# Fc1 of a spectral-convolution kernel: from float32 blocks with per-block weights to one float32r pass over split stacks

## The chip, the cores and the metric

One Trainium2 chip, all 8 cores. The input has 32 images of 8 channels and 256 x 256 pixels; each core takes 4 images and runs them one after the other, with no traffic between cores. The metric is the device time in microseconds of the slowest core.

## The reference, cut to what matters

Two residual layers follow a group normalisation each. The first is a masked 3x3 convolution with 32 hidden channels. The second is a Fourier layer network in 4 groups of 10 channels, and its last two lines are what this change is about:

```python
for i in range(4):
    h1 = _spectral_conv(h, sp_w1[i], sp_w2[i])
    h2 = _gconv1x1(h, w_w[i], w_b[i])
    h = h1 + h2
    if i < 3:
        h = _gswish(h, betas[i])
h = _gswish(_gconv1x1(h, fc1_w, fc1_b), betas[3])   # per group: 10 -> 128 channels
return _gconv1x1(h, fc2_w, fc2_b)                   # per group: 128 -> 2 channels
```

So fc1 makes, for every pixel and each of 4 groups, 128 hidden values from 10 channels; a Silu follows (the factors of the swish are folded into the weights); fc2 makes 2 output channels per group from the 128.

## The kernel before, in words

The program is written engine by engine, with semaphores between them; the order of each engine is the order of its code. `image(i)` stands once on each engine. Per image there are a convolution stage, a first transform, four spectral layers (`pixels(lay)` on TensorE, with the pixel values left in `hmem`), and the fc stage, which this change rewrites.

**Layout.** An image's rows are cut in four strips of 64 (partitions 32r to 32r+31 of SBUF, r = 0 to 3). In each strip a partition holds one of 10 channels of one of NBLK = 3 row blocks, interleaved (partition 3*channel + block), and partition 30 and 31 hold ones for the bias. A *unit* u (PU = 11 of them) is two image rows of every block: `unit(u)` is 128 partitions x 4 groups x 512 pixels of `hmem`. A unit holds 3 blocks k x 4 groups g = BLOCKS = 12 products p, and an image FFP = 128 products (the last unit's third block is outside of the image). Each product has four *tiles*, one for each strip: 128 hidden channels x 512 pixels, one PSUM bank.

**fc1 (L766).** For product p, four matmuls, one for each strip, on four row tiles of the array: 32 partitions of the unit times a 32 x 128 weight. As all three blocks lie in the same 32 partitions, the weight is one of three (`block_w`), with zeros where the partition belongs to another block. These three weights are built once by VectorE (`weights_of_blocks`, L1173), kept in memory (`blockw_d`) and loaded again for each image over `single` (L455). Operands are float32.

**Silu (L857).** ScalarE takes each product in two instructions: the first tile (one bank, 128x512), then the other three (three banks, 128x1536), and writes them to one of four buffers (`act(p)`).

**fc2 (L777).** Four matmuls per product, on four column tiles: 128 hidden channels x 32 outputs, over the Silu's output. Two products make a *batch* m (BATCHES = 64 per image); a batch is summed in one PSUM bank, which is one of the banks that fc1 left (`fc_bank`, `sum_bank`), and VectorE adds it to the residual in `xo` (L1227), once per batch.

**Order.** TensorE (L790): fc1 of product 2m, fc1 of product 2m+1, then fc2 of the two products before, each with its waits on the Silu. VectorE, besides the sums, does statistics of the next image (L982) and, in the last eight batches, prepares its operands. SP (SyncE) issues the loads of the next image (`load`), paced by `s_silu`; the result's `store`, in three pieces of units, four DMAs of 8 partitions at a time; and `residual`. Ahead of the stage, in the last spectral layer, ScalarE and VectorE take each unit out of PSUM, two banks each (L856, L1218).

## Time and profile before

| | |
|---|---|
| three timed runs | 2038.89 us median (2035.78 to 2052.0) |
| the profiled execution | 2030.28 us |
| its span on the slowest core (core 4) | 2028.5 us; the others 2021.9 to 2028.5 us |
| TensorE | 1947.9 us busy, 96% |
| ScalarE | 1341.0 us busy, 66% |
| VectorE | 924.6 us busy, 46% |
| granted TensorE clock, mean | 0.992 |

The profiled execution took 2030.28 us, 1.8 us more than its span (the launch around it) and 8.6 us less than the median of the timed runs. PE is TensorE, PEld its weight loads, DVE VectorE, ACT ScalarE, SPq the queue that issues DMAs. A float32 matmul of the program is two MATMUL records in the trace, so L770's x4096 are 2048 matmuls (512 per image) and L781's the same. The core's time divides in four images; the fc stages run from 290 to 547 us, 781 to 1038, 1272 to 1529 and 1763 to 2020, rounded.

### The profile page before, as it was taken

The numbers are of one execution on the slowest core, as the hardware profiler recorded it, in microseconds if no ns is written. First come the engines' busy times: TensorE is split into PE (matmuls) and PEld (weight loads), VectorE is DVE, ScalarE is ACT, GpSimd is POOL, SyncE is SP. The second block draws the span as 40 slices with busy tenths as digits, with TensorE's granted clock in tenths as the row PEclk, the third lists the DMA queues.
The fourth block names the chain that finished last, engine by engine and source line by source line (L and its number), as shares of the span: only waits on it lengthen the run. The fifth ranks groups of instructions, "written<-read, shape, count | busy, mean of one in ns | idle before, by whom it ended". The sixth has DMA issues, their size and how long they took to land.

```text
span 2028.5 us, 66131 instructions; the slowest of 8 cores (2021.9 to 2028.5 us)
## 1 busy us (share of the span) xinstructions
PE 1947.9 (96%) x30788; PEld 778.7 (38%) x30788; DVE 924.6 (46%) x1265; ACT 1341.0 (66%) x1317; POOL 48.1 (2%) x55
## 2 busy tenths in 40 slices
PE   4799999999999999999999999999999999999998
PEld 1355542222245553222224556222223555522222
DVE  6777741222357773122156776222226677511111
ACT  1144449999824347999964443999993444499997
POOL 6100000000000000000000000000000000000000
PEclk9799999999999999999999999999999999999999
DMA  8211121221041011132123111013204111101000
GB/s 213 76 43 28 27 49 35 57 54 28 20 113 32 17 35 30 45 68 39 18 52 85 27 28 50 20 45 71 23 15 100 39 27 27 49 1 19 9 17 11
DMA packets 64267, 88.42 MB, mean 44 GB/s; under 512 B 10896, under 2 KB 60016, under 8 KB 61808
## 3 DMA queue, kind: packets, MB, share of 16 engines
q1 hardware_dynamic: 59817, 78.20, 16.7%
q10 hardware_dynamic: 4175, 5.98, 1.0%
q8 instruction: 242, 3.96, 0.9%
q14 instruction: 33, 0.27, 0.1%
HBM read 66.51 MB, written 17.63 MB: 41 GB/s over the span
## 4 chain that ended last, share of the span: by engine, by line
PE 90%; DVE 3%; ACT 3%; DVEq 1%; issue 1%; ACTq 0%; POOL 0%
PE PS L770 26%; PE PS L781 23%; PE PS L707 9%; PE PS L715 8%; PE PS L660 7%; PE PS L593 5%; PE PS L533 4%; PE PS L622 2%; PE PS L543 1%; ACT hmem L854 1%; PE PS L678 1%; PE PS L638 1%; PE PS L643 1%; ACT work L861 1%; DVEq L1152 0%
## 5 line engine op out<-in xcount | busy, mean ns | idle before, releaser
L861 ACT ACTIVATE work<-PS 128x512 f32<-128x512 f32 x608 | 575.4, 1028 | 43.1 <-PE PS L770 43.1
L770 PE MATMUL PS<-hmem,single 32*128 32x512 f32 x4096 | 567.1, 637 | 6.7 <-ACT work L861 4.4
L770 PEld LDWEIGHTS PS<-hmem,single 32*128 32x128 f32 x4096 | 167.3, 183 | 406.5 <-ACT work L861 114.9
L781 PE MATMUL PS<-work,f2w 128*32 128x512 f32 x2432 | 297.4, 599 | 0.0
L854 ACT ACTIVATE hmem<-PS 128x2048 f32<-128x2048 f32 x132 | 248.0, 1879 | 60.0 <-PE PS L715 44.0
L835 ACT ACTIVATE gst<-PS 128x264 f32<-128x264 f32 x80 | 29.6, 424 | 376.1 <-PE PS L638 191.1
L1227 DVE SCALAR_TENSOR_TENSOR work<-PS,work 128x512 f32<-128x512 f32 x132 | 91.3, 692 | 396.8 <-PE PS L781 396.8
L1140 DVE STREAM_TRANSPOSE work<-hmem 128x2048 f32<-128x2048 f32 x108 | 238.3, 2274 | 46.4 <-ACT hmem L854 46.4
L861 ACT ACTIVATE gst<-PS 128x512 f32<-128x512 f32 (+1 forms) x256 | 249.3, 1037 | 0.0
L715 PE MATMUL PS<-late,gst 24*128 24x256 f32 x2816 | 185.7, 396 | 0.3 <-issue 0.3
L715 PEld LDWEIGHTS PS<-late,gst 24*128 24x128 f32 x2816 | 131.4, 185 | 97.4 <-issue 76.5
L1227 DVE SCALAR_TENSOR_TENSOR wspec<-PS,wspec 128x512 f32<-128x512 f32 x80 | 55.3, 692 | 245.9 <-PE PS L781 245.9
L861 ACT ACTIVATE hmem<-PS 128x512 f32<-128x512 f32 (+1 forms) x160 | 155.1, 1021 | 14.1 <-PE PS L770 14.1
L707 PE MATMUL PS<-hmem,mix 30*32 30x512 f32 x4224 | 156.2, 601 | 7.2 <-DVE gst L1131 4.0
L660 PE MATMUL PS<-work,late 32*24 32x512 f32 (+1 forms) x3840 | 146.3, 550 | 0.8 <-issue 0.8
L781 PEld LDWEIGHTS PS<-work,f2w 128*32 128x32 f32 x2432 | 61.0, 109 | 210.1 <-issue 76.6
L781 PE MATMUL PS<-gst,f2w 128*32 128x512 f32 x1024 | 133.3, 592 | 0.0
L843 ACT ACTIVATE hmem<-PS,early 128x1536 f32<-128x1536 f32 x32 | 49.3, 1542 | 118.5 <-PE PS L533 118.5
L533 PE MATMUL PS<-work,early 32*64 32x510 f32 (+1 forms) x1536 | 100.0, 625 | 12.8 <-DVEq L1060 9.6
L660 PEld LDWEIGHTS PS<-work,late 32*24 32x24 f32 x3840 | 79.0, 96 | 43.4 <-issue 17.1
L781 PE MATMUL PS<-hmem,f2w 128*32 128x512 f32 x640 | 85.2, 605 | 3.5 <-ACT gst L861 3.5
L593 PE MATMUL PS<-work,late 128*32 128x120 f32 x2816 | 84.3, 271 | 0.8 <-DVE work L873 0.7
(145 smaller groups left out, 1393.0 us busy)
## 6 DMA issues: line engine op xcount, KB each, us to landing
work<-in_x SPq DMA_DIRECT2D x161, 128.0 KB, 2.5
wspec<-in_spec_w SPq DMA_DIRECT2D x96, 90.0 KB, 2.1
hmem<-x_d SPq DMA_DIRECT2D x16, 528.0 KB
x_d<-work SPq DMA_DIRECT2D x64, 128.0 KB, 3.0
wspec<-in_spec_w SPq DMA_DIRECT2D x96, 60.0 KB, 2.1
single<-blockw_d SPq DMA_DIRECT2D x4, 768.0 KB, 4.8
work<-x_d SPq DMA_DIRECT2D x48, 64.0 KB
wspec<-x_d SPq DMA_DIRECT2D x48, 64.0 KB
```

Of the source, the lines that this page charges most:

```text
L533: mm = nc.tensor.matmul(to[:, :, lo:hi], c1w[32 * r:32 * r + 32, dx, :], rows[32 * r:32 * r + 32, 2 * u:2 * u + 2, lo + dx - 1:hi + dx - 1 ...
L593: mm = nc.tensor.matmul(to, sums[:, pick, :], by[:, :, t:WID:2, :, s], start=begin, stop=end, tile_position=(0, p), skip_group_check=True)
L660: mm = nc.tensor.matmul(to, fcol[32 * r:32 * r + 32, b, :], part[32 * r:32 * r + 32, :, :, b, :], start=b == 0, stop=b == 7, tile_position ...
L707: mm = nc.tensor.matmul(PS[32 * s:32 * s + 32, at + r, :], w, src, start=first, stop=not first, tile_position=(32 * r, 32 * s), skip_group ...
L715: mm = nc.tensor.matmul(PS[:, at + r, y * W:y * W + W], gst[32 * r:32 * r + MODES, 2 * u + y, :, :].rearrange("p s o -> p (s o)"), invc[32 ...
L770: mm = nc.tensor.matmul(PS[:, fc_bank(p, r), :], block_w[32 * r:32 * r + 32, k, g, :], unit(u)[32 * r:32 * r + 32, g, :], start=True, stop ...
L781: mm = nc.tensor.matmul(PS[32 * c:32 * c + 32, bank, :], f2w[:, k, g, :], act(p)[:, c, :], start=first, stop=not first, tile_position=(0, ...
L843: nc.scalar.activation(hid[u % 2][:, 0:512 * RELU_SPLIT], PS[:, bank:bank + RELU_SPLIT, :].rearrange("p a b -> p (a b)"), ACT.Relu, bias=c ...
L854: nc.scalar.activation(unit(u), PS[:, at:at + 4, :], ACT.Silu).then_inc(s_hrow, 1)
L861: nc.scalar.activation(act(p)[:, strips, :], PS[:, bank:bank + (3 if rest else 1), :], ACT.Silu).then_inc(s_silu, 1)
L1140: V.transpose(to, unit(u)).then_inc(s_tr, 1)
L1227: V.scalar_tensor_tensor(rows, PS[:, sum_bank(m), :], f2b[:, 0:1] if nth == 0 else 0.0, rows, ALU.add, ALU.add).then_inc(s_fo, 1)
```

## The change

- **Layout.** `unit(u)` becomes 2048 contiguous elements per partition.
- **Stacks.** For each unit and block, a *stack* of 128 x 2048 elements is made (`STACKS` = 32 per image, 16 tiles each): in every strip, 10 partitions with the high part of the block's channels, 10 with the low part, 10 with the high part again, and the two rows of ones. High part: VectorE copies the unit to float32r (`split`), and subtracts it from the unit, which leaves the low part in the unit. `shuffle` picks the block's 10 high rows three times (two STREAM_SHUFFLE of 128x1024). SP then overwrites the middle 10 rows by the low ones, with four DMAs of 10 partitions x 8 KB from SBUF to SBUF (`lows`), a strip each. `rounded` copies the whole stack onto itself as float32r. Four slots hold stacks; `lows` and `shuffle` work two stacks ahead, `rounded` one.
- **Weights.** One 128 x 4 x 128 weight in float32r (`f1w`), high rows over the first two thirds, low rows over the last, built once (`split_weights`). `block_w`, its copy in memory and its load per image are gone.
- **fc1** is one float32r matmul per tile, into a ring of seven banks, in groups of 4 and 3 tiles in turn (`GROUPS`, `NG` = 147 per image). **ScalarE** runs one Silu per group, over 4 and 3 banks. **TensorE** issues fc1 two groups ahead of the Silu, then fc2 of each product whose four tiles are complete.
- **fc2** is float32 as before, but sums the 12 products of a whole unit in the eighth bank. VectorE adds it once per unit; the first fc2 of a unit waits for that.
- In the last layer's pixels ScalarE takes three banks and VectorE one, and VectorE does the first unit's split, the first shuffles and the first rounding between them.
- The next image's loads start a unit later (`PACED_FROM` 2), its statistics one batch later.

```diff
@@ inverse banks, helpers @@
-        def fc_bank(p, r):
-            return 4 * (p % 2) + r if r else 4 * (p % 4 in (1, 2))
...
-        def unit(u):
-            return hmem[:, :].rearrange("p (s z) -> p s z", s=4)[:, :, u * ROW2:u * ROW2 + ROW2]
+        SUM_BANK = 7
+        def group_with(tile):
+            return 2 * (tile // 7) + (tile % 7 >= 4)
+        def act_of_group(q):
+            return (acts[:, 0:2048], acts[:, 2048:4096], single[:, :], spare)[q % 4].rearrange("p (s z) -> p s z", s=4)
+        def unit(u, mem=hmem):
+            return mem[:, 2048 * u:2048 * u + 2048].rearrange("p (s z) -> p s z", s=4)
+        def high(u):
+            if u >= 3:
+                return unit(u % 2)
+            return xt[:, 2048 * (u % 2):2048 * (u % 2) + 2048].rearrange("p (s z) -> p s z", s=4)
+        def stack(n, h=hmem, w=work):
...
@@ SP @@
-                sp_.dma_start(single[:, 0:NBLK * FCW1], blockw_d[:, :]).then_inc(s_blockw, 16)
                 residual(0)
                 residual(1)
+                def lows(n):
+                    u, k = divmod(n, NBLK)
+                    sp_.wait_ge(s_shuffled, i * STACKS + (n + 1))
+                    for c in range(4):
+                        sp_.dma_start(stack(n)[32 * c + WID:32 * c + 2 * WID], unit(u)[32 * c + k:32 * c + 3 * WID:NBLK]
+                                      ).then_inc(s_stack[n % SLOTS], 16)
+                for n in range(2):
+                    lows(n)
                 for u in range(PU):
                     for k in range(NBLK):
+                        if NBLK * u + k + 2 < STACKS:
+                            lows(NBLK * u + k + 2)
@@ TensorE @@
+                def fc1(q):
+                    first, count = GROUPS[q]
+                    for tile in range(first, first + count):
+                        n, g, r = tile // (4 * G), tile // 4 % G, tile % 4
+                        if tile % (4 * G) == 0:
+                            pe.wait_ge(s_round, i * STACKS + (n + 1))
+                        mm = nc.tensor.matmul(PS[:, tile % 7, :], f1w[32 * r:32 * r + 32, g, :],
+                                              stack(n, hmem_r, work_r)[32 * r:32 * r + 32, g, :],
                                               start=True, stop=True, tile_position=(32 * r, 0))
+                    mm.then_inc(s_fc1, 1)
...
+                for q in range(NG):
+                    pe.wait_ge(s_silu, i * NG + (q + 1))
+                    if q + 2 < NG:
+                        fc1(q + 2)
+                    first, count = GROUPS[q]
+                    for p in range(first // 4, (first + count) // 4):
+                        fc2(p)
@@ ScalarE @@
-                for s in range(2 * FFP):
...
+                for q in range(NG):
+                    act_.wait_ge(s_fc1, i * NG + (q + 1))
+                    first, count = GROUPS[q]
+                    nc.scalar.activation(act_of_group(q)[:, 0:count, :], PS[:, first % 7:first % 7 + count, :],
                                          ACT.Silu).then_inc(s_silu, 1)
@@ VectorE @@
+            def split(i, u, strips=slice(0, 4)):
+                V.tensor_copy(high(u)[:, strips, :].bitcast(F32R), unit(u)[:, strips, :])
+                V.drain()
+                V.tensor_tensor(unit(u)[:, strips, :], unit(u)[:, strips, :], high(u)[:, strips, :], ALU.subtract)
+                V.drain()
+            def shuffle(i, n, half=None):
+                u, k = divmod(n, NBLK)
+                for part in (0, 1) if half is None else (half,):
+                    strips = slice(2 * part, 2 * part + 2)
+                    V.stream_shuffle(stack(n)[:, strips, :], high(u)[:, strips, :], [NBLK * (q % WID) + k for q in range(3 * WID)] + [30, 31])
+                if half != 0:
+                    V.drain().then_inc(s_shuffled, 1)
+            def rounded(i, n):
+                dve.wait_ge(s_stack[n % SLOTS], 64 * (i * (STACKS // SLOTS) + (n // SLOTS + 1)))
+                V.tensor_copy(stack(n, hmem_r, work_r), stack(n)).then_inc(s_round, 1)
...
+                rounded(i, 1)
+                shuffle(i, 2)
                 for m in range(1, BATCHES + 1):
                     dve.wait_ge(s_fc2, i * BATCHES + m)
+                    if m % (BLOCKS // 2) == 0 or m == BATCHES:
...
+                        V.scalar_tensor_tensor(rows, PS[:, SUM_BANK, :], f2b[:, 0:1], rows, ALU.add, ALU.add)
+                        V.drain().then_inc(s_fo, 1)
+                    if m % 2 == 0 and m // 2 + 1 < STACKS:
+                        rounded(i, m // 2 + 1)
+                    if m % 2 == 0 and m // 2 + 2 < STACKS:
+                        shuffle(i, m // 2 + 2)
+                    if m % (BLOCKS // 2) == 1 and m // (BLOCKS // 2) + 1 < PU:
+                        split(i, m // (BLOCKS // 2) + 1)
```

How instructions stand on two engines. First VectorE, at the start of an image's fc stage, in the kernel before: L1218 takes the last layer's pixels out of PSUM, L1227 adds a batch's sum.

```order
L1131 COPY gst<-PS 128x4x22x3 [waits inverse_rows]
L1218 COPY hmem<-PS 128x2x512 [waits unit_summed] x11
L1227 SCALAR_TENSOR_TENSOR work<-PS,late,work 128x512 [waits fc2_done,residual0_loaded]
L1227 SCALAR_TENSOR_TENSOR work<-PS,work 128x512 [waits fc2_done] x5
L1227 SCALAR_TENSOR_TENSOR work<-PS,late,work 128x512 [waits fc2_done]
```

The same place after the change: L1263 takes the last unit out of PSUM, L1225 is `rounded` (the stacks' slots are seen as stacks_in_work), L1218 `shuffle`, L1208 and L1210 `split`, L1283 the sum of a unit.

```order
L1263 COPY hmem<-PS 128x512 [waits unit_summed]
L1225 CAST stacks_in_work<-work 128x2048 [waits stack1_loaded]
L1218 STREAM_SHUFFLE work<-work 128x1024 x2
L1208 CAST work<-hmem 128x2048 [waits fc2_done]
L1210 TENSOR_TENSOR hmem<-hmem,work 128x2048
L1225 CAST stacks_in_work<-work 128x2048 [waits stack2_loaded,fc2_done]
L1218 STREAM_SHUFFLE work<-work 128x1024 x2
L1225 CAST stacks_in_work<-work 128x2048 [waits stack3_loaded,fc2_done]
L1218 STREAM_SHUFFLE work<-work 128x1024 x2
L1283 SCALAR_TENSOR_TENSOR work<-PS,late,work 128x512 [waits residual0_loaded,fc2_done]
```

Where sums alone stood, VectorE now rounds one stack, which waits for that stack's DMAs (stack2_loaded is the semaphore of its slot), and only then shuffles the next one, whose DMAs can start after that.

SP at the same place, before: L455 loads the blocks' weights, L440 the residual, L372 the next image.

```order
L423 DMA wspec<-in_spec_w 32x3x240
L455 DMA single<-blockw_d 128x1536 [waits fc_weights_of_blocks_stored,modes_mixed]
L440 DMA work<-x_d 8x2048 x12
L440 DMA wspec<-x_d 8x2048 x12
L372 DMA work<-in_x 128x1x256 [waits silu_done] x16
```

And after, where L458 is the residual, L479 is `lows` and L393 loads the next image:

```order
L441 DMA wspec<-in_spec_w 32x3x240
L458 DMA work<-x_d 8x2048 [waits modes_mixed]
L458 DMA work<-x_d 8x2048 x11
L458 DMA wspec<-x_d 8x2048 x12
L479 DMA work<-hmem 10x2048 [waits stack_shuffled]
L479 DMA work<-hmem 10x2048 x3
L479 DMA work<-hmem 10x2048 [waits stack_shuffled]
L479 DMA work<-hmem 10x2048 x3
```

The weights' load has gone, and four DMAs for each stack, which wait for its shuffle, have come into the same queue as the next image's loads.

## Rows read from the trace of the kernel before

**Rows 1.** Stages: busy time by engine, granted clock (PEclk), DMA share, GB/s.

```profile
core 4: us, PE busy (x) PEld busy (x) DVE busy (x) ACT busy (x) POOL busy (x), PEclk, DMA share, GB/s
263.00:277.00 14.00, 11.17 (x205) 5.87 (x204) 4.90 (x4) 4.10 (x4) 0.00 (x0) 0.90 0.52 108
290.00:547.00 257.00, 254.66 (x2044) 68.30 (x2036) 60.17 (x98) 242.05 (x257) 0.86 (x1) 1.00 0.16 34
398.00:406.00 8.00, 8.00 (x68) 2.14 (x64) 2.08 (x3) 7.54 (x9) 0.00 (x0) 1.00 0.46 91
```

**Rows 2.** The chain of work that ended last, 398 to 406.4 us: start, us, what.

```profile
398.31 2.20 PE PS L770 x16
400.51 1.85 PE PS L781 x16
402.36 2.09 PE PS L770 x16
404.45 1.85 PE PS L781 x16
```

**Rows 3.** Instructions in order of time, 402.2 to 406.3 us: start, us, what.

```profile
402.29 2.16 PE L770 MATMUL PS<-hmem,single 32*128 32x512 f32 x16
...
403.45 3.77 ACT L861 ACTIVATE work<-PS 128x512 f32<-128x512 f32 x4 [0.28 <-PE PS L770]
```

**Rows 4.** ScalarE by line and shape: xcount, busy, mean ns.

```profile
L861 ACT ACTIVATE work<-PS 128x1536 f32<-128x1536 f32 x304 | 442.5, 1456 | 0.0
L854 ACT ACTIVATE hmem<-PS 128x2048 f32<-128x2048 f32 x132 | 248.0, 1879 | 60.0 <-PE PS L715 44.0 <-PE PS L707 16.0
...
L861 ACT ACTIVATE work<-PS 128x512 f32<-128x512 f32 x304 | 182.5, 600 | 43.1 <-PE PS L770 43.1
```

**Rows 5.** VectorE by line and shape: xcount, busy, mean ns.

```profile
L1140 DVE STREAM_TRANSPOSE work<-hmem 128x2048 f32<-128x2048 f32 x108 | 238.3, 2274 | 46.4 <-ACT hmem L854 46.4
...
L873 DVE TENSOR_TENSOR work<-wspec,work 128x480 f32<-128x480 f32 x120 | 69.3, 652 | 1.0
...
L1218 DVE COPY hmem<-PS 128x1024 f32<-128x1024 f32 x44 | 53.9, 1225 | 49.0 <-PE PS L715 28.6 <-PE PS L707 20.4
...
L1063 DVE STREAM_TRANSPOSE work<-work 128x512 f32<-128x512 f32 x32 | 22.5, 702 | 0.5
...
L1115 DVE TENSOR_TENSOR work<-work,biasn 128x40 f32<-128x40 f32 x16 | 3.6, 228 | 1.3
...
L1176 DVE STREAM_SHUFFLE single<-hmem 128x512 f32<-128x512 f32 x3 | 2.0, 725 | 0.0
...
L1179 DVE TENSOR_SCALAR single<-single,early 128x512 f32<-128x512 f32 x3 | 1.3, 480 | 0.1
...
L925 DVE TENSOR_SCALAR mix<-hmem,fscale 128x32 f32<-128x32 f32 x2 | 0.4, 238 | 0.1
```

**Rows 6.** The DMA queue of SP, 1855 to 1885 us.

```profile
1863.23 9.12 SPq L450 DMA_DIRECT2D out_x<-work  x12
1874.73 4.00 SPq L440 DMA_DIRECT2D work<-x_d  x12
```

**Rows 7.** Waits of SP, 1860 to 1880 us: total, times, longest.

```profile
SPq L440 <- DMA out_x<-work: 2.4, 1, 2.4
```

**Rows 8.** DMA issues: count, KB each, median us from issue to landing.

```profile
work<-in_x SPq DMA_DIRECT2D x161, 128.0 KB, 2.5
...
wspec<-in_spec_w SPq DMA_DIRECT2D x96, 60.0 KB, 2.1
```

**Rows 9.** The DMA queue of SP, 402 to 420 us.

```profile
409.95 1.50 SPq L440 DMA_DIRECT2D work<-x_d  x4
```

**Rows 10.** Stretches of 2 us, columns as in rows 1.

```profile
66.00:68.00 2.00, 0.37 (x8) 0.27 (x16) 1.80 (x4) 1.07 (x1) 0.00 (x0) 1.00 0.00 0
...
270.00:272.00 2.00, 0.19 (x6) 0.00 (x0) 0.00 (x0) 0.00 (x0) 0.00 (x0) 1.00 0.46 86
272.00:274.00 2.00, 0.97 (x34) 0.65 (x34) 0.00 (x0) 0.00 (x0) 0.00 (x0) 1.00 0.51 123
274.00:276.00 2.00, 2.00 (x35) 0.32 (x17) 1.23 (x1) 1.02 (x1) 0.00 (x0) 0.54 0.56 139
```

More of the change, by code:

```diff
@@ L8 @@
 F32 = mybir.dt.float32
+F32R = mybir.dt.float32r
 ACT = mybir.ActivationFunctionType
@@ L145, in split_signs @@
     row = np.arange(128) % 32
-    for k in range(NBLK):
-        inside[:, 8 + k] = (row < NBLK * WID) & (row % NBLK == k) | (row == NBLK * WID)
+    inside[:, 8] = (row // WID == 2) | (row == 31)
+    inside[:, 9] = 1.0 - 2.0 * inside[:, 8]
     for r in range(4):
@@ L207, in program @@
         WORK = 18432
+        with nc.sbuf_tensor("stacks_in_work", [128, WORK], F32R) as work_r:
+            pass
         work = sb("work", [128, WORK])
@@ L1203, in image @@
                 if i == 0:
-                    weights_of_blocks()
+                    split_weights()
                 for lay in range(LAYERS - 1):
@@ L1217, in image @@
                     at = pixel_bank(LAYERS - 1, u)
[L1218 to L1229 removed]
+                    V.tensor_copy(unit(u)[:, 3:4], PS[:, at + 3:at + 4, :]).then_inc(s_hlast, 1)
@@ new lines, in image @@
+                    if 1 <= u <= 4:
+                        dve.wait_ge(s_hrow, i * (4 * PU) + (3 * PU + 1))
+                        V.drain()
+                        split(i, 0, slice(u - 1, u))
+                    elif 5 <= u <= 8:
+                        shuffle(i, *divmod(u - 5, 2))
+                    elif u == 9:
+                        rounded(i, 0)
+                rounded(i, 1)
+                shuffle(i, 2)
+                for m in range(1, BATCHES + 1):
+                    dve.wait_ge(s_fc2, i * BATCHES + m)
+                    if m % (BLOCKS // 2) == 0 or m == BATCHES:
+                        u = (m - 1) // (BLOCKS // 2)
+                        q = sum(u >= b for _, b in PIECES)
+                        a = PIECES[q][0]
+                        if u == a:
+                            dve.wait_ge(s_xr[q % 2], i * sum(OUTS[q % 2::2]) + sum(OUTS[q % 2:q + 1:2]))
+                        rows = xo[q % 2][:, (u - a) * ROW2:(u - a) * ROW2 + ROW2]
+                        V.scalar_tensor_tensor(rows, PS[:, SUM_BANK, :], f2b[:, 0:1], rows, ALU.add, ALU.add)
[6 more added lines that the diff above has]
+                        split(i, m // (BLOCKS // 2) + 1)
```

134 lines of the change are left out of this document (52 added, 82 removed).

## The prediction, made before the changed kernel was run

> **What bounds the kernel now.** I read the page's head first (TensorE 96% busy, ScalarE 66%), then the stages, the chain of waits, and last the prices of single instructions. The fc stage of an image, 290 to 547 us, takes 257 us, with TensorE busy 254.7 and ScalarE 242.1 of them, at the full clock of 2.4 GHz [rows 1]. Four such stages are 1028 of the 2028 us, and the change touches little else. Inside, the chain is TensorE alone: 2.20 us of fc1 and 1.85 of fc2, then 2.09 and 1.85, so a batch of two products takes 4.0 us, and 64 of them 256 [rows 2]. ScalarE is close behind. A batch's four Silus would last 2 x (0.600 + 1.456) = 4.11 us by their means [rows 4], but four of them end after 3.77 us [rows 3]: back to back each overlaps the one before by 0.11 us, (4.11 - 3.77) / 3. VectorE is nearly idle here, 60 of 257 us, and the DMA engines are busy 16% of the time [rows 1]. So the stage has two tight engines and two slack ones, and the change moves work from the tight to the slack.
>
> **What the change takes from TensorE.** fc1's 16 records of a batch become 8. A record is issued each 0.135 us now (2.16 us for 16 [rows 3]). Of the new one the trace shows nothing. It can't be slower than one of the two records that it replaces, 0.135 us, and half of that, 0.07, is my lower bound. A stack is 16 tiles, two batches: fc2 2 x 1.85 = 3.7 us and fc1 16 x 0.07 to 0.135 = 1.1 to 2.2, together 4.8 to 5.9 us, where two batches take 8.0 now. I take 5.9; nothing below depends on which. If the clock stood at 1.2 GHz, it would be 9.6 to 11.8.
>
> **What it takes from ScalarE.** A pair of groups is 7 tiles: 2048 elements at 1.879 us and 1536 at 1.456 [rows 4], less the overlap twice, 3.11 us. Sixteen tiles cost 3.11 x 16 / 7 = 7.11 us, and 32 stacks 227.5. The next Silu's input is always there, as fc1 runs two groups ahead and TensorE has 1.2 us free in each stack. If VectorE and the DMAs kept up, ScalarE would set the stage at about 229 us, 28 less than now.
>
> **What it adds to VectorE.** Per stack:
> - `shuffle`, two STREAM_SHUFFLE of 128x1024. One of 128x512 takes 0.725 us; the transpose, which costs the same at 512 (0.702), grows by (2274 - 702) / 1536 = 1.02 ns an element [rows 5]. So 0.725 + 0.52 = 1.25, twice 2.5 us.
> - `rounded`, a copy of 128x2048 inside SBUF to float32r. The trace has none. The cheapest neighbour is L1179, 480 ns for 512 against L925's 238 for 32: 0.50 ns an element, so 1.25 us. The dearest is the copy out of PSUM, 1.225 for 1024, so 2.3 us [rows 5]. I take 1.3, as L1179 too stays in SBUF with one source, and keep 2.3 for the range.
> - `split`, once in three stacks: such a copy, 1.3, and a subtraction, 0.652 + 1568 x 0.96 ns = 2.2 us (the slope from 652 at 480 and 228 at 40 [rows 5]), 3.5 in all. Against this the sums fall from 6 to 1 per unit.
>
> A stack costs VectorE 2.5 + 1.3 + 3.5 / 3 + 0.3 for the sum = 5.3 us, and with statistics 6. That is under 7.11. By busy time VectorE fits.
>
> **The term that decides: the order of rounding, shuffling and DMAs.** The order on VectorE is round stack n+1, shuffle n+2, and at the next stack: round n+2, shuffle n+3. Rounding n+2 waits for the DMAs of n+2, which start after its shuffle. Behind that waiting copy everything on VectorE stands still, the shuffle of n+3 first of all. So at most one stack's DMAs are under way, and a stack can't take less than
>
> round 1.3 + shuffle 2.5 + two semaphores and a drain 0.2 + D,
>
> where D is the time from the issue of the first of the four DMAs to the landing of the last. A split (3.5 us) lies within D and costs nothing as long as D is longer. So a stack takes 4.0 + D, and the stage is bound by this and not by ScalarE once D is over 3.1.
>
> D has no row of its own: no DMA of the program goes from SBUF to SBUF. The neighbours:
> - A single DMA lands after 2.1 to 2.5 us [rows 8]. Four issues on SP take 1.5 us [rows 9], so the last starts 1.1 after the first. 2.1 + 1.1 = 3.2 is the least that I can see.
> - The result's stores have the same shape: four DMAs at a time, a strip each, 8 partitions of 8 KB. Twelve of them, issued from 1863.23, have landed at 1874.73, when SP's wait of 2.4 us for them ends [rows 6, 7]: 11.5 us. Less 2.1 of latency that is 0.78 us for each, so four take 2.1 + 3.1 = 5.2. With 10 rows for 8, if that counts, 6.0.
> - In the stretch from 263 to 277 us only the residual's loads run, 8 partitions of 8 KB each. They move 108 GB/s [rows 1]. Four DMAs of 80 KB at this rate are 3.0 us, plus 2.1: 5.1.
>
> I take D = 5.5, between the two for stores; it has loads of the next image beside it in the same queue. The range is 3.2 to 6.2. A stack then takes 9.5 us against 8.0 now.
>
> The Trainium skill bears on this on two pages, which disagree here. "SBUF — State Buffer", section "Door 1: The DMA port swizzle", says that groups of four partitions share one of 16 ports, which together carry 435 GB/s. The stack's rows 12 to 15 are such a group, so four rows of 8 KB would take 1.2 us at 27 GB/s, and four DMAs in turn 4.8; by it D would be 6.9 with the 2.1 above, and the whole 2189 + 30 x 4 x 1.4 = 2357. That speaks against this change more strongly than the stores' rows do, and the trace of before, 0.78 us for a DMA with two such groups, does not bear it out fully. The other page is named with the first rival.
>
> **The sum.** The first two stacks are made ready under the last layer's pixels. Rounding stack 2 starts 1.3 + 2.5 + 0.1 + 5.5 = 9.4 us after the stage's start, rounding stack 31 at 9.4 + 29 x 9.5 = 285. Then come the copy, 1.3, the last 16 tiles at ScalarE's pace, 7.1, and the last fc2, 1.4: 295 us. That is 38 more than 257, and 152 for four images. The other edits are small. In the last layer ScalarE's 1536 elements (1.46 us) and VectorE's copy with a quarter split (about 1.9) both fit in the 2.1 us of a unit. The weights' load per image was hidden. Building them once gets some 2 us shorter. So 2030.3 + 152 - 2 = 2180 for an execution like the profiled one, and with the 8.6 us by which the median of the timed runs stands above it, **2189 us**.
>
> **Rivals.**
> - *The DMAs land soon, and ScalarE sets the pace (0.28).* For it: 3.2 us is possible by the rows, and neither end of these DMAs is in memory outside of the core, where all rows of D have one. Against it: four issues alone take 1.5 us, and both rows with several such DMAs say over 5. At D = 3.1 the stage is 229 us, 28 less, and the whole 2039 - 112 = 1927. At D = 3.7 it is 29 x 7.7 + 7.6 + 9.8 = 241, the whole 1973. The skill's "DMA: Bandwidth & Descriptors", section "Anatomy of one DMA — SWDGE (gpsimd) path", has about 2.0 us plus the bytes at 436 GB/s; 320 KB would then land after 2.7 us, which is this rival at its best, 1927.
> - *It evens out (0.09).* Round, shuffle and D add up to 8.2 us: (295 - 257) / 30 = 1.27 less than in my forecast, so D = 4.2. Within 0.17 us of that the total stays within 1%: 2019 to 2059.
> - *The copy to float32r runs at one element a cycle (0.09).* 2.3 us for 1.3: each of 30 rounds gets 1.0 us longer, 120 in all: about 2309. Slower from D = 3.2 on, whatever else holds. For it is only that the trace shows no copy that changes type.
> - *TensorE's clock falls (0.07).* TensorE would be idle 3.6 of 9.5 us. The trace shows the fall from 2.4 to 1.2 GHz at 274, after a stretch with 1.16 us busy in 4, and no fall after 0.37 busy in 2 at 66 us [rows 10]. At 1.2 GHz TensorE needs 9.6 to 11.8 us for a stack; if it stayed there, the stage would take up to 32 x 11.8 = 378 us. But then it is fully busy, and a busy stretch brings the clock back. Half the time low gives 0.5 to 1 us a stack over my forecast at most: about 2280.
>
> **How the numbers follow.** The forecast (D from 4.4 to 6.2, a stack of 8.4 to 10.2 us) has 0.47. With D = 4.4 the total is 2189 - 30 x 4 x 1.1 = 2057, with 6.2 it is 2273; so this is its own range. The cases: faster by over 1% with the first rival, 0.28; within 1% 0.09; slower 0.47 + 0.09 + 0.07 = 0.63. One per cent is about what a measurement of this kernel can tell from no change. The range of 8 in 10 reaches up to 2300, which leaves out 0.04, and down to 1950, which leaves out the lower part of the first rival, 0.14.
>
> **What the changed kernel's profile would show.** Right: L1225 (`rounded`) waits for a DMA, 2 to 5 us each time; one L1225 to the next takes 8.4 to 10.2 us; ScalarE's L886 is idle behind fc1, which waits for L1225; the mean of 128x1024 shuffles is 1.25 us and of L1225 1.3; TensorE busy below 80% in the stage. Right in its parts: two Silus back to back in 3.1 us. Wrong: L1225 with no wait before it and L886 back to back, at 7.1 us a stack, would mean that D is 3 us or less. L1225 at 2.3 us, or the granted clock at 1.2 GHz through much of the stage, would be the third and fourth rival.

## The result and the profile after

The changed kernel takes 2351.3 us (median of 4 runs, 2340.7 to 2396.6) against 2045.5 for the kernel before on the same chip; the ratio is 1.150, 95% interval 1.142 to 1.157. It is slower, as forecast, but by 306 us where the forecast had 150, and above the top of the range, 2300. In some executions the cores of one die, at a lower granted clock, take some per cent longer: the ratios here leave these out, the medians do not.

The page of after: the granted clock by slices, the chain of waits, and the costliest groups of fc1, Silu and rounding (line, engine, operation, count, busy, mean ns, idle before and what ended it).

```profile
span 2338.9 us, 62583 instructions; the slowest of 8 cores (2309.7 to 2338.9 us)
...
PEclk9899987887899997887799998888779999887878
...
PE 39%; DMA 22%; DVEq 14%; SPq 12%; DVE 9%; issue 2%; ACT 1%; ACTq 1%
...
L886 ACT ACTIVATE work<-PS 128x2048 f32<-128x2048 f32 (+1 forms) x296 | 485.8, 1671 | 218.8 <-PE PS L800 217.8
...
L800 PE MATMUL PS<-stacks_in_h,f1w 32*128 32x512 f32 x1216 | 230.5, 572 | 217.0 <-DVE stacks_in_h L1225 198.0
...
L1225 DVE CAST stacks_in_h<-hmem 128x2048 fp32r<-128x2048 f32 x76 | 93.3, 1227 | 331.4 <-DMA hmem<-hmem 313.9
```

Read from the last row upwards, this is the waiting that the forecast described: rounding (L1225) waits for a stack's DMAs, fc1 (L800) for rounding, Silu (L886) for fc1. In the stage's chain, the DMAs, DVEq L1220 (the drain that waits for the two shuffles, so it stands for their 2.5 us) and SPq L479 (the issues) have taken the place that TensorE alone held in [rows 2]. One turn of it, in image 3:

```profile
2104.62 1.23 DVE stacks_in_work L1225
2105.85 2.51 DVEq L1220
2108.38 0.72 SPq L479
...
2109.90 0.72 SPq L479
...
2110.66 3.83 DMA work<-hmem
...
2114.59 1.23 DVE stacks_in_work L1225
```

The stages of images 0, 1 and 3, columns as in [rows 1]:

```profile
286.00:621.00 335.00, 250.61 (x1544) 58.74 (x1552) 172.26 (x220) 235.83 (x148) 0.86 (x1) 0.81 0.30 56
856.00:1197.00 341.00, 247.70 (x1536) 57.95 (x1536) 172.32 (x219) 236.69 (x148) 0.86 (x1) 0.81 0.30 55
2012.00:2331.00 319.00, 246.91 (x1536) 57.82 (x1536) 156.39 (x183) 235.58 (x147) 0.00 (x0) 0.82 0.19 38
```

From the first fc1 to the last fc2 the four stages take 334.5, 340.7, 340.2 and 318.6 us, where each took 258.9 before (first and last instruction of the two lines in the traces). No engine is busy more than 80%, and the granted clock is 0.80 to 0.82 in the four stages, where it was 1.00.

One turn of the loop in image 3, where no loads of a next image run beside: VectorE, then SP's DMA queue over the same time (start us, us, what, idle before).

```profile
2104.62 1.23 DVE L1225 CAST stacks_in_work<-work 128x2048 fp32r<-128x2048 f32 x1 [4.79 <-DMA work<-hmem]
2105.77 1.30 DVE L1218 STREAM_SHUFFLE work<-hmem 128x1024 f32<-128x1024 f32 x1
2106.98 1.34 DVE L1218 STREAM_SHUFFLE work<-hmem 128x1024 f32<-128x1024 f32 x1
2108.79 1.23 DVE L1208 CAST hmem<-hmem 128x2048 fp32r<-128x2048 f32 x1 [0.47 <-PE PS L812]
2110.10 2.29 DVE L1210 TENSOR_TENSOR hmem<-hmem 128x2048 f32<-128x2048 f32 x1
2114.59 1.23 DVE L1225 CAST stacks_in_work<-work 128x2048 fp32r<-128x2048 f32 x1 [2.19 <-DMA work<-hmem]
```

```profile
2108.38 3.00 SPq L479 DMA_DIRECT2D work<-hmem  x4
```

Rounding and two shuffles take 3.7 us, SP issues four DMAs from 2108.38 on, and 6.2 us later the next rounding starts: 9.97 us a stack. The split (L1208, L1210) lies inside D and costs nothing. In image 3 D is 6.2 to 6.7 us in all turns (median 6.3); with the next image's loads in the queue mostly 6.4 to 7.1, so a stack takes 10.2 to 10.9. And in images 0 to 2 two or three turns take 14.8 to 18.8 us. The first:

```profile
495.43 1.23 DVE L1225 CAST stacks_in_h<-hmem 128x2048 fp32r<-128x2048 f32 x1 [6.17 <-DMA hmem<-hmem]
...
511.12 1.23 DVE L1225 CAST stacks_in_h<-hmem 128x2048 fp32r<-128x2048 f32 x1 [8.99 <-DMA hmem<-hmem]
```

```profile
492.00 0.56 SPq L487 DMA_DIRECT2D scr_d<-mv  x1
492.61 1.88 SPq L401 DMA_DIRECT2D work<-in_x  x3
499.22 3.15 SPq L479 DMA_DIRECT2D hmem<-hmem  x4
502.96 0.35 SPq L491 DMA_DIRECT2D gst<-scr_d  x1
```

Near each such turn stands one of the DMAs that carry the next image's statistics through memory (L487 and L491): a column of 128 values of 4 bytes each out, a row back to all partitions.

### The profile page after: what moved, and what is told of

Read it like the earlier page. It is cut to its first block, busy times and chain, and to the rows that moved or that the text cites. A ratio compares the mean times of both kernels' runs of the same rounds, so it can differ in the third digit from the quotient of the medians.

```text
span 2338.9 us, 62583 instructions; the slowest of 8 cores (2309.7 to 2338.9 us)
## 1 busy us (share of the span) xinstructions
PE 1917.2 (82%) x28740; PEld 736.0 (31%) x28740; DVE 1383.3 (59%) x1799; ACT 1339.2 (57%) x881; POOL 48.4 (2%) x55
## 4 chain that ended last, share of the span: by engine, by line
PE 39%; DMA 22%; DVEq 14%; SPq 12%; DVE 9%; issue 2%; ACT 1%; ACTq 1%
DMA hmem<-hmem 14%; DVEq L1220 13%; SPq L479 12%; DMA work<-hmem 8%; PE PS L735 8%; PE PS L743 7%; PE PS L688 6%; DVE stacks_in_h L1225 4%; PE PS L621 4%; PE PS L561 4%; PE PS L812 3%; DVE stacks_in_work L1225 3%; PE PS L650 2%; PE PS L571 1%; PE PS L800 1%
## 5 line engine op out<-in xcount | busy, mean ns | idle before, releaser
L886 ACT ACTIVATE work<-PS 128x2048 f32<-128x2048 f32 (+1 forms) x296 | 485.8, 1671 | 218.8 <-PE PS L800 217.8
L812 PE MATMUL PS<-work,f2w 128*32 128x512 f32 x2072 | 475.3, 718 | 11.5 <-DVEq L1284 11.2
L800 PE MATMUL PS<-stacks_in_h,f1w 32*128 32x512 f32 x1216 | 230.5, 572 | 217.0 <-DVE stacks_in_h L1225 198.0
L812 PE MATMUL PS<-single,f2w 128*32 128x512 f32 x1160 | 380.3, 753 | 3.7 <-DVEq L1284 3.7
L886 ACT ACTIVATE single<-PS 128x2048 f32<-128x2048 f32 (+1 forms) x148 | 274.0, 1852 | 139.0 <-PE PS L800 138.9
L812 PE MATMUL PS<-gst,f2w 128*32 128x512 f32 x864 | 298.7, 756 | 2.1 <-DVEq L1284 2.1
L1225 DVE CAST stacks_in_h<-hmem 128x2048 fp32r<-128x2048 f32 x76 | 93.3, 1227 | 331.4 <-DMA hmem<-hmem 313.9
L800 PEld LDWEIGHTS PS<-stacks_in_h,f1w 32*128 32x128 f32 x1216 | 86.4, 209 | 579.1 <-issue 205.7
L800 PE MATMUL PS<-stacks_in_work,f1w 32*128 32x512 f32 x832 | 152.2, 571 | 113.4 <-DVE stacks_in_work L1225 86.9
L886 ACT ACTIVATE gst<-PS 128x1536 f32<-128x1536 f32 x144 | 210.1, 1459 | 27.9 <-PE PS L800 27.5
L1218 DVE STREAM_SHUFFLE hmem<-hmem 128x1024 f32<-128x1024 f32 x152 | 195.3, 1336 | 0.0
L1225 DVE CAST stacks_in_work<-work 128x2048 fp32r<-128x2048 f32 x52 | 63.8, 1227 | 178.3 <-DMA work<-hmem 178.1
L800 PEld LDWEIGHTS PS<-stacks_in_work,f1w 32*128 32x128 f32 x832 | 57.8, 208 | 344.0 <-issue 120.6
L561 PE MATMUL PS<-work,early 32*64 32x510 f32 (+1 forms) x1536 | 101.5, 634 | 13.4 <-DVEq L1085 9.8
```

The costliest lines, as they stand in the source:

```text
L800: mm = nc.tensor.matmul(PS[:, tile % 7, :], f1w[32 * r:32 * r + 32, g, :], stack(n, hmem_r, work_r)[32 * r:32 * r + 32, g, :], start=True, ...
L812: mm = nc.tensor.matmul(PS[32 * c:32 * c + 32, SUM_BANK, :], f2w[:, k, g, :], act_of_tile(4 * p + c), start=kg == 0, stop=kg == BLOCKS - 1 ...
L886: nc.scalar.activation(act_of_group(q)[:, 0:count, :], PS[:, first % 7:first % 7 + count, :], ACT.Silu).then_inc(s_silu, 1)
L1218: V.stream_shuffle(stack(n)[:, strips, :], high(u)[:, strips, :], [NBLK * (q % WID) + k for q in range(3 * WID)] + [30, 31])
L1225: V.tensor_copy(stack(n, hmem_r, work_r), stack(n)).then_inc(s_round, 1)
```

## The experiments

Theory A: the loop round + shuffle + D sets the stage. Rivals: TensorE with its low clock (B), ScalarE's groups (C), and, inside D, issues against bytes. All ratios are to the kernel before, run on the same chip; after stands at 1.150. D is read as above, from the first issue to the next rounding.

**1. Without the stacks' DMAs** (`no_lows`).

```diff
 def lows(n):
     sp_.wait_ge(s_shuffled, i * STACKS + (n + 1))
-    for c in range(4):
-        sp_.dma_start(stack(n)[32 * c + WID:...], unit(u)[32 * c + k:...]).then_inc(s_stack[n % SLOTS], 16)
...
 def rounded(i, n):
-    dve.wait_ge(s_stack[n % SLOTS], ...)
```

> The changed kernel without the four DMAs of each stack (the lows' rows of a stack keep what the shuffle put there, so the low part of fc1's product is left out); rounding waits for nothing but the shuffle. Theory A, the loop round + shuffle + D on VectorE sets the stage: with D gone the loop is 4.0 us and VectorE's work 5.5 to 6, under ScalarE's 7.1 us a stack, so L1225 to L1225 falls from 10.3 to 7.1-7.4 us, a stage from 333 us to about 240, the whole from 2351 to 1950-1990. Rival B, TensorE at a granted clock near 0.8 with float32r records dearer than I took them: the stage stays over 290 us and the whole over 2150, with L886 still idle behind fc1 and TensorE over 95% busy. Rival C, ScalarE's groups of 4 and 3 tiles cost more than 7.1 us a stack (a gap at each of two groups): TensorE waits for L886 and a stack takes 8 us or more, the whole 2070 or more.

1951.9 us, ratio 0.954 (0.947 to 0.960). The stage of image 0:

```profile
282.00:520.00 238.00, 205.74 (x1531) 50.92 (x1535) 172.57 (x217) 228.37 (x147) 1.34 (x1) 0.95 0.18 37
```

ScalarE is busy 228.4 of these 238 us, a stack takes 7.3 to 7.6 us on the mean of an image, and the clock is back at 0.95. Theory A holds; B and C fall (that the clock rose by itself leaves a part of B open, which experiment 5 settles). This is also what the change would be worth with its DMAs for nothing: 4.6%.

**2. D by bytes: half rows and sixteenths** (`half_lows`, `tiny_lows`).

```diff
-        sp_.dma_start(stack(n)[rows], unit(u)[rows])
+        sp_.dma_start(stack(n)[rows, 0:2], unit(u)[rows, 0:2])                  # half_lows
+        sp_.dma_start(stack(n)[rows, 0:1, 0:128], unit(u)[rows, 0:1, 0:128])    # tiny_lows
```

> The changed kernel with the same DMAs of a stack, but half of each row (4 KB instead of 8 KB; the low part of tiles of strips 2 and 3 is left out). It splits D, 6.4 us now, in issues and latency against bytes. Theory A1, issues (3.1 us for four) and a fixed latency make D: it falls by less than 0.6 us, L1225 to L1225 stays at 9.7-10.3 us, the whole 2280 to 2351. Theory A2, the bytes make it (four rows on one port, 1.2 us a DMA, four in turn): D falls by about 2.4 us, a stack takes 7.9 us, the whole about 2060-2090. Rival B (TensorE's clock sets the stage): no change at all, 2340-2360.

> The changed kernel with the stacks' DMAs cut to 512 bytes of each row (1/16 of the bytes; the rest of the low part is left out): the third point of D against bytes, after 6.4 us at 8 KB and 4.7 at 4 KB a row. If bytes count at the same slope all the way (0.43 us per KB of row), D is 3.2 us, a stack is at the loop's 7.1-7.3 us, which is ScalarE's pace too, and the whole 1960-1990. If issues and latency are a floor that the bytes only then rise above (four issues 3.1 us, of which the last begins 2.3 after the first, plus a landing of 2.1 or more): D is 4.3-4.7, a stack 8.2-8.5, the whole 2110-2184.

2184.6 us (2155.2 to 2288.4), ratio 1.057 (1.049 to 1.065), and 2118.7, ratio 1.039 (1.033 to 1.044). A turn of each, issue and rounding:

```profile
1988.37 3.00 SPq L479 DMA_DIRECT2D work<-hmem  x4
```

```profile
1992.99 1.23 DVE L1225 CAST stacks_in_work<-work 128x2048 fp32r<-128x2048 f32 x1 [2.00 <-DMA work<-hmem]
```

```profile
1898.83 3.00 SPq L479 DMA_DIRECT2D work<-hmem  x4
```

```profile
1903.07 1.23 DVE L1225 CAST stacks_in_work<-work 128x2048 fp32r<-128x2048 f32 x1 [0.58 <-DMA work<-hmem]
```

D is 4.6 us with half of the bytes and 4.2 with a sixteenth, after 6.2 with all. The issues take 3.00 us in all three, so the fourth is issued about 2.3 us after the first; 4.2 less 2.3 leaves 1.9 us to land. That is a floor, as the second theory of tiny_lows had it. D fell by 1.6 us at half size, so neither half_lows' A1 (under 0.6 us) nor its A2 (2.4 us) came out: the bytes cost 2.0 us of D at full size, 0.4 at half.

**3. The statistics' DMAs on another queue** (`pool_stats`). I took the long turns for a matter of SP's order: the stacks' DMAs behind a wait for the column.

```diff
-    to_memory(u - 6) ... to_everyone(u - 6)        # SP
+    pool.wait_ge(s_xcol, ...); nc.gpsimd.dma_start(scr_d, mv) ...
+    pool.wait_ge(s_xput, ...); nc.gpsimd.dma_start(everyone, scr_d) ...
```

> The changed kernel with the four small DMAs per image of the next image's statistics (to memory and back to all partitions) issued by GpSimd instead of SP, whose queue also holds the stacks' DMAs. Theory A: the two or three stacks of 15 to 19 us in each of images 0 to 2 go, some 44 us in all, and the rest stays at 10.3 us a stack: the whole falls from 2351 to 2300-2312. Rival D, these long stacks come from elsewhere (the next image's loads or the stores beside them): they stay, and the whole is 2340-2360.

2362.9 us, ratio 1.154 (1.145 to 1.164): theory A of this expectation is wrong. The long turns stay, at 17 to 21 us. GpSimd's queue, SP's queue and VectorE (L1213 is rounding here):

```profile
492.48 0.74 POOL L1360 DMA_DIRECT2D scr_d<-mv  x1 [242.68 <-DVEq L1023]
507.73 0.56 POOL L1362 DMA_DIRECT2D gst<-scr_d  x1 [14.51 <-DMA scr_d<-mv]
```

```profile
491.71 3.13 SPq L479 DMA_DIRECT2D hmem<-hmem  x4
```

```profile
508.16 1.23 DVE L1213 CAST stacks_in_h<-hmem 128x2048 fp32r<-128x2048 f32 x1 [16.01 <-DMA hmem<-hmem]
```

GpSimd waits 14.5 us for the column of 512 bytes, and VectorE 16.0 for a stack whose DMAs were issued from another queue, the first less than 1 us before the column's. The way back, the row, can't be what held them: it was issued at 507.73. In the trace's record of single packets the stack's forty rows of 8 KB had all been moved by 496.6; but 30 of the 44 signals on its semaphore came only between 500.5 and 508.0, among the column's own sixteen (500.4 to 507.4). In the first long turn of the changed kernel, above, the rows themselves also come late, from 500 to 510.

**4. Without the statistics' DMAs** (`no_stats`; VectorE writes a constant instead).

```diff
-    to_memory(u - 6) ... to_everyone(u - 6)
-    dve.wait_ge(s_xall, ...)
+    V.memset(everyone, 1.0); V.drain()
```

> The changed kernel without the two pairs of small DMAs per image that carry the next image's statistics through memory (a column of 128 values of 4 bytes each out, a row of 512 bytes back to each partition); VectorE writes a constant in their place, so the statistics of images 1 to 3 are left out. With these DMAs on GpSimd's queue the stacks of 15 to 20 us stayed. Theory F, the column's DMA (landing after 8 to 15 us) holds the DMA engines themselves, and a stack's rows wait in them, whichever queue issued it: the long stacks go, all are 10-10.6 us, the whole 2295-2320. Theory G, they come from something else at that place (the stores, the next image's loads into the same partitions): they stay, 2340-2360.

2305.5 us, ratio 1.132 (1.123 to 1.140), 46 us less than after (37 by the ratios). No turn takes over 11.1 us; the means are 10.34, 10.32, 10.31 and 10.14. The next image's loads are all there, so they alone don't make a long turn. Theory F, with experiment 3's order of events: the column holds up the DMAs beside it, whichever queue issued it. Whether it would without those loads was not tried. The trace of before shows its price too (L461 there):

```profile
L461 SPq DMA_DIRECT2D scr_d<-mv x6: 358/362/363, 443.7 to 1450.9; - x6
...
DMA to landing us min/median/max: 10.0/10.9/13.6
```

There nothing but the next image's loads was behind it.

**5. A warmer TensorE** (`warm`).

```diff
         if tile % (4 * G) == 0:
+            if n > 1:
+                spin(tile % 7, 2)
             pe.wait_ge(s_round, i * STACKS + (n + 1))
```

> The changed kernel with two more matmuls of 128x504 float32 (results never read) ahead of each wait of fc1 for the next stack, so that TensorE's pauses get shorter and the granted clock rises from 0.82 in the stage. Theory A, the loop on VectorE and the DMAs sets the pace, TensorE's clock costs nothing: granted clock 0.9 or more in the stage, L1225 to L1225 unchanged at 10.3 us, the whole 2335-2360. Rival B, the low clock costs something on the way from L1225 through fc1 and Silu to the fc2 that VectorE waits for: the whole falls to 2300 or less.

2321.1 us, ratio 1.137 (1.132 to 1.142). In image 3 the clock is 0.94, after 0.83, with the same window of both:

```profile
1990.00:2300.00 310.00, 267.86 (x1605) 72.06 (x1601) 156.10 (x182) 227.96 (x143) 0.00 (x0) 0.94 0.20 40
```

```profile
1990.00:2300.00 310.00, 242.69 (x1842) 63.24 (x1821) 166.42 (x201) 228.16 (x144) 0.00 (x0) 0.83 0.20 42
```

The stage of image 3 takes 317.7 us after 318.6, and the median turn in all images is what it was (10.4, 10.3, 10.4, 10.1). So the clock costs the loop nothing. The 30 us less were not expected by either theory. Of the 23 by which the profiled executions differ, 0 to 3 us an image come from between the stages; most of the rest lies in the long turns, of which this execution had five, where after had seven. Whether the warmth has a part in these was not tried.

**6. The issues shared by two queues** (`pool_half`).

```diff
-    for c in range(4):
+    for c in range(2):       # SP; strips 2 and 3 are issued by GpSimd at the same time
```

> The changed kernel with a stack's DMAs shared out: strips 0 and 1 issued by SP, strips 2 and 3 at the same time by GpSimd. It splits D in issuing and moving. If the issues in a row count (3.1 us for four on SP), D falls by about 1.5 us, to 4.9, a stack to 8.8, the whole to about 2170. If the bytes are moved one DMA after another whatever the queue, D falls by less than 0.5: 2290-2350. If GpSimd's own way to issue takes long, D rises and the whole is over 2360.

2279.5 us, ratio 1.114 (1.108 to 1.119). D goes to 5.9 us (median of image 3), where 4.9 was expected: issuing in a row is worth 0.4 us, as the second theory had it. The total lies below that theory's 2290, as this execution has four long turns, of 13 to 18 us, where after had seven.

**7. Which rows: side by side, or apart** (`rows_together`, `rows_spread`; one execution each, so only D is read).

```diff
+    stack(n)[32 * c + 12:32 * c + 16]     <- unit(u)[32 * c + k + 6:...:3]      # rows_together
+    stack(n)[32 * c + 10:32 * c + 20:3]   <- unit(u)[32 * c + k:...:9]          # rows_spread
```

> The changed kernel whose stacks' DMAs move 4 of the 10 rows of each strip, whole rows of 8 KB, the four that lie side by side in partitions 12 to 15 of a strip (40% of the bytes; the rest of the low part is left out). With 10 rows D is 6.2 us, with 10 half rows 4.6, with 10 rows of 512 bytes 4.2. Theory P, rows of such a group of four partitions are moved in turn and the group with most rows sets the time: D stays at 5.8-6.2, a stack at 10 us. Theory Q, all bytes of the DMA share one rate, whatever partitions they lie in: 40% of the bytes, D 4.2-4.7, a stack 8.0-8.5 us, the whole 2120-2190. By the port rule of the Trainium skill's page SBUF — State Buffer, section Door 1: The DMA port swizzle, it would be theory P.

> The same with four rows that lie three partitions apart (10, 13, 16 and 19 of a strip; sources 9 partitions apart), so that at most two lie in one group of four partitions. Same bytes, same number of DMAs as rows_together. Theory P: D is shorter than there by about half of the bytes' share, 4.4-5.2 us against 5.8-6.2. Theory Q: no difference over 0.2 us between the two.

A turn of rows_together, then of rows_spread:

```profile
2061.64 2.46 SPq L479 DMA_DIRECT2D hmem<-hmem  x4
```

```profile
2067.44 1.23 DVE L1225 CAST stacks_in_h<-hmem 128x2048 fp32r<-128x2048 f32 x1 [5.86 <-DMA hmem<-hmem]
```

```profile
1901.12 2.45 SPq L479 DMA_DIRECT2D work<-hmem  x4
```

```profile
1905.17 1.23 DVE L1225 CAST stacks_in_work<-work 128x2048 fp32r<-128x2048 f32 x1 [1.42 <-DMA work<-hmem]
```

Four rows of ten lying in partitions 12 to 15 of a strip need 5.8 us, nearly as much as all ten; four rows lying apart need 4.1, no more than the floor. Theory P holds: not the bytes, but how many rows of one group of four partitions there are. The sources differ too, at most two rows of a group in the first and one in the second; a part of them in the 1.7 us is not ruled out.

**8. The order of the four DMAs** (`alternate`).

```diff
-    for c in range(4):
+    for c in (0, 2, 1, 3):
```

> The changed kernel with the four DMAs of a stack issued for strips 0, 2, 1, 3 instead of 0, 1, 2, 3; all else the same. Theory P2: strips 0 and 1 share one way into the memory, strips 2 and 3 another (by the Trainium skill's SBUF — State Buffer, section Door 1: The DMA port swizzle, partitions 32 apart share a port and those 64 apart don't). Estimated from the runs: rows of one group of four need 1.2 us a DMA (D falls by 1.6 us when the bytes are halved, two DMAs in turn behind the third's issue at 1.55 us: 1.55 + 2.4 + 2.0 = 5.95 to 6.2), and with issues 0.77 us apart in the new order the last DMA meets only its own bytes: 2.3 + 1.2 + 2.0 = 5.5. D falls by 0.6-0.8 us, a stack to 9.4-9.6 us in image 3, the whole from 2351 to about 2255-2285. Theory P1, each strip has its own way: the order doesn't matter, D and the whole unchanged (2335-2360).

2257.9 us, ratio 1.104 (1.098 to 1.111): 93 us less for one line, of which the usual turns give 77 (0.67 us in each of 116).

```profile
2037.26 3.00 SPq L479 DMA_DIRECT2D work<-hmem  x4
```

```profile
2042.71 1.23 DVE L1225 CAST stacks_in_work<-work 128x2048 fp32r<-128x2048 f32 x1 [1.43 <-DMA work<-hmem]
```

D falls from 6.3 to 5.6 us (medians of image 3), and the median turn there from 10.1 to 9.4. Theory P2 forecast this: strips 0 and 1 stand in each other's way, and so do 2 and 3. That the order counts is shown; that it is these pairs is argued, as no other order was run. Then the runs give one account of D, an estimate with two numbers fitted to them, 1.35 and 1.9: issues 0.77 us apart, 1.35 us for four rows of 8 KB of one group, 1.9 to land. In the old order strips 2 and 3 go in turn from 1.54 us on: 1.54 + 2.7 + 1.9 = 6.1 (measured 6.2). In the new order the last is issued at 2.31: 2.31 + 1.35 + 1.9 = 5.56 (5.5). The four rows side by side, issues 0.63 apart: 1.26 + 2.7 + 1.9 = 5.9 (5.8). The measured ones are the turns shown; the medians of image 3 lie up to 0.15 us above them. The other points fit less well: half rows 2.31 + 0.68 + 1.9 = 4.9 by this (4.6), rows apart 4.5 (4.1), and with two queues one would expect 0.3 + 2.7 + 1.9 = 4.9, where 5.9 was measured. What GpSimd's issue adds stays open.

**9. Another stack ahead** (`ahead`), and three variants of it.

```diff
-    if m % 2 == 0 and m // 2 + 2 < STACKS:
-        shuffle(i, m // 2 + 2)
+    if m % 2 == 0 and m // 2 + 3 < STACKS:
+        shuffle(i, m // 2 + 3)
...
-    if NBLK * u + k + 2 < STACKS:
-        lows(NBLK * u + k + 2)
+    if NBLK * u + k + 3 < STACKS:
+        lows(NBLK * u + k + 3)
```

> The changed kernel with shuffling one stack further ahead: at each step VectorE rounds stack j+1 and shuffles j+3 (j+2 before), a unit is split two batches sooner, SP issues a stack's DMAs one place sooner, and stacks 15 to 31 lie in other units of the same memory. Two stacks' DMAs can be under way, and D may last 10 us without anybody waiting. All the work and all DMAs are there. Theory A: ScalarE then sets the pace, 7.1-7.4 us a stack, a stage of about 240 us, the whole 1950-2000, faster than the kernel before (2045). Rival B, TensorE's clock and fc1: the stage stays over 290 us, the whole over 2150. Rival E, the DMAs' own rate (issues 3.1 us and landing 6.4 us for a stack, none overlapping with the next stack's): 6.4 to 8 us a stack between waits, L1225 still waits for its DMA, the whole 1980-2080.

2023.9 us, ratio 0.990 (0.982 to 0.998). All DMAs are there, 6 to 18 us pass from a stack's first issue to its rounding, and the stages take 252.5, 257.7, 249.9 and 242.9 us. With the same work in another order (and stacks 15 to 31 in other units of the same memory), the kernel goes from 15% slower to 1% faster. It stays above theory A's 2000 and inside rival E's 1980 to 2080, and E is right in part: L1225 still waits for DMAs, 23 times and 69.1 us in all, after 492 in 122 waits before this edit. TensorE's own waits say where else (total, times, longest):

```profile
PE PS L800 <- ACT single L886: 59.1, 92, 1.6
PE PS L812 <- DVEq L1284: 45.3, 36, 2.8
```

The second is the sum of a unit, late behind a split. `early_split` moves the split two batches sooner, and the stage's first shuffles behind a rounding:

```diff
+    if m in (2, 3):
+        shuffle(i, m + 1)
+    if m % (BLOCKS // 2) == 3 and ...:      # was BLOCKS // 2 - 1
         split(i, ...)
```

> The kernel of the run ahead with VectorE's order mended at two places: a unit's split comes two batches sooner (it stood just before the sum for which TensorE's next unit waits, 45.3 us of waits behind DVEq L1284 in the profile of ahead), and at the stage's start the split of unit 1 comes ahead of the batches and the shuffles of stacks 3 and 4 are put behind the rounding of stack 2 (the first gap there, 12 us between two L1225, becomes under 8). Theory A: ScalarE (229 us of Silu a stage) is then the only bound left but for the statistics: a stage 4 to 9 us shorter than in ahead, the whole 1985-2010. Rival H, the waits behind the sum only shift to ScalarE, which had slack there: 2018-2030, as ahead.

2012.7 us, ratio 0.986 (0.981 to 0.990), which can't be told from ahead. The wait for the sum fell to 13.4 us, but fc1's waits for rounding rose from 27.5 to 51.4: rival H in part, though the wait has shifted to VectorE's rounding and not to ScalarE. `stats_apart` sends the statistics' row later and takes it back later:

```diff
-    (u, k) in ((6, 1), (7, 1)): to_memory    ((6, 2), (7, 2)): to_everyone    CENTRED_AT, VARIANCE_AT = 44, 50
+    (u, k) in ((6, 1), (7, 2)): to_memory    ((7, 0), (8, 1)): to_everyone    CENTRED_AT, VARIANCE_AT = 46, 55
```

> The kernel of the run early_split with the statistics' steps further apart: VectorE takes the column back 8 and 9 batches after it was sent (6 before), and SP issues the row's DMA one to two stacks later, when the column has landed, so it doesn't wait with a stack's DMAs behind it. Same DMAs, same sizes. Theory F says that the column's 8 to 15 us in the DMA engines are then hidden by the stacks' slack: up to 3 us an image less than early_split for images 0 to 2, the whole 1970-2000. If nothing waited for them any more in early_split: no difference within 0.5%.

2013.6 us, ratio 0.980 (0.974 to 0.987): inconclusive. A turn of 13.7 to 15.6 us behind the first column is still there in images 0 to 2. `alternate_apart` has the strips' new order as well:

> The kernel of the run stats_apart with the four DMAs in the order 0, 2, 1, 3. There two stacks' DMAs may be under way and D may last 10 us. Theory: D no longer decides outside of the few stacks behind the statistics' column, so the 0.7 us come back in few of the stacks: the whole within 0.5% of stats_apart (ratio to the kernel before 0.975-0.985). If D still set the pace in most stacks: 20 us or more less.

1986.4 us, ratio 0.970 (0.963 to 0.977), the best of all, 3% under the kernel before. The gain on stats_apart, 1% by the ratios, is more than expected, and its interval touches that one's; which turns it comes from is not settled, as the longest of an image differ by 6 us (10.8 to 17.1). Its stage of image 3:

```profile
1731.00:1966.00 235.00, 199.42 (x1527) 48.66 (x1523) 158.24 (x183) 228.27 (x146) 0.00 (x0) 0.97 0.22 53
```

ScalarE is busy 228 of 235 us. That is now the bound.

## Why the prediction was right and wrong

**Right, and shown:** what bounds the stage. The change takes TensorE off the stage's path and leaves ScalarE at 228 to 231 us (227.5 forecast), but the order on VectorE lets only one stack's DMAs be under way: taking the DMAs away (1) or reaching one stack further (9) brings the stages to 233-242 and 243-258 us. Also right: the copy to float32r at 1.23 us (1.3), the shuffle at 1.34 (1.25), the split hidden inside D, L1225 waiting 4.0 us on the mean ((331.4 + 178.3) / 128; 2 to 5 forecast), TensorE busy under 80% in the stage. L1225 to L1225 was to take 8.4 to 10.2 us; a usual turn takes 9.9 to 10.9.

**Wrong: the size of the term D, and what else meets it.** The forecast had 2180 for the profiled execution, which took 2340.7. The 160 us, in the sizes of the traces:

- *D, 86 us.* Taken as 5.5 us, it is 6.2 to 6.7, and up to 7.1 with loads beside. Rounding, shuffles and semaphores were 0.2 us cheaper than the 4.0 forecast, so a usual turn is 10.24 us (mean of the 109 turns from stack 2 on that are not long) in place of 9.5: 0.74 x 29 x 4. The 5.5 stood between the two values from the stores of [rows 6, 7], 5.2 and 6.0; I should have stood at the upper end. I also read these rows only in part: SP issued the twelve stores in 9.12 us, 0.76 each, and the new DMAs are issued 0.76 us apart as well. So the 0.78 us that I took for a store's share of the moving is the pace of issuing. The four loads' 1.50 us [rows 9], from which I had the lower bound of 3.2 and the case against the first rival, are another kind of DMA: from SBUF to SBUF four take 3.0. And the third neighbour's one common rate, 108 GB/s [rows 1], is not what moves these rows: experiment 7 shows that rows of one group of four partitions go in turn, and experiment 8 agrees with the same for strips 0 and 1, and 2 and 3.
- *The long turns, 44 us* (seven that take 115.8 us, less 7 x 10.24; experiment 4 took 46 away). No step of the forecast had them: this term stood at nothing, and no reason was given. The column's 10.9 us to landing stood in the trace of before; but I looked only at what a DMA of my own size needs, not at what else would be in the DMA engines while everybody waits for it.
- *The stage's end, 13 us.* From the last rounding to the last fc2 12.8 to 13.1 us, where I had 9.8.
- *The stage's start, 5 us.* Rounding stack 2 starts 12.3 to 13.2 us after the first fc1, where I had 9.4. That is 13 us for four; 8 of them are in the 258.9 us which the stage of before takes by this measure, where the sum had 257.
- *Outside the stages, 13 us.* Between them 236 to 238 us, where it was 232, 14 to 15 in all; the first begins 4 us sooner, where 2 were forecast. warm gives 0 to 3 us an image of it back, so part is the clock.

These are 161 us in all, so nothing of size remains open in the total.

**The rule that I set aside.** The Trainium skill's "SBUF — State Buffer", section "Door 1: The DMA port swizzle", has four neighbouring partitions on one port, partitions 32 apart on the same and 64 apart on the other port of the cluster. Rows_together against rows_spread (5.8 against 4.1 us) agrees with the first part, alternate (6.2 to 5.5) with the two others. I had applied only the first, as four DMAs in turn: 6.9 us and 2357 in all, and gave it no chance of its own among the rivals. That total lies within 6 us of the measured one, but by chance: its turn of 10.9 us is 0.7 over the usual one, which happens to stand in for the long turns and the stage's end. Applied whole (two strips a port, 1.2 us a DMA by the Trainium skill's 27 GB/s) with the issues that the runs show, it gives an estimate of 1.54 + 2.4 + 1.9 = 5.85 us, where the 1.35 us fitted to the runs gives 6.1.

**The rivals.** DMAs that land soon: D is twice what that rival needed, and its best case, 1927, would need less than no_lows takes (1952). The Trainium skill's "DMA: Bandwidth & Descriptors" ("Anatomy of one DMA — SWDGE (gpsimd) path") has a fixed 2.0 us for a DMA of GpSimd's queue, and the floor of 1.9 on SP's agrees; its common rate for all bytes does not hold for rows that lie so: 2.7 us by it, 6.2 measured. The copy at one element a cycle: no, 1.23 us. TensorE's clock did fall, to a mean of 0.80 to 0.82 in all four stages, for which I had 0.07; but as warm shows it costs the loop nothing, and the loop's pauses are what lowers it. As a cause of the time this rival falls, as an event it came.

## What to carry to other kernels

Before work moves to an idle engine, write down its instructions in order with the waits among them: an engine that is 59% busy can still set the pace if what it waits for could start only after its own last instruction. Reaching one stack further with the same work brought back 327 us, more than any detail of the DMAs. For a DMA that somebody waits for, count the issues, the rows in the fullest group of four partitions, and the other DMAs that are under way then. And where four DMAs go to the four strips of 32 partitions, try the order 0, 2, 1, 3: it took 0.7 us off each turn here.

## What the runs showed of the hardware

- Four DMAs inside SBUF, each of ten rows of 8 KB, take 3.0 us to issue on SP (2.5 with four rows each); twelve stores with eight rows took 9.12 [rows 6], and four loads with eight rows 1.50 [rows 9]. With 512 bytes a row the last has landed 1.9 us after its issue.
- The rows' place counts for more than their bytes: 40% of the bytes take 5.8 us side by side and 4.1 apart, all of them 6.2.
- A DMA of 128 values of 4 bytes to memory lands after 8 to 15 us, and in pool_stats a stack's DMAs issued beside it from another queue were done as late, though their rows had been moved 11 us before.
- The granted clock stood at 0.80 to 0.82 on average in the stages where TensorE, busy about 75% of the time, paused up to 4 or 5 us in a usual turn; in no_lows, with TensorE busy 86%, it was 0.95.
